# Idle TensorE products of 512 columns in place of 128 in an eight-core transformer kernel

### What does this kernel compute?

```python
m = silu(mod) @ w_ada + b_ada            # nine shifts, scales and gates
h = _ln(x) * (1 + sc_msa) + sh_msa
x = x + self_attn(h) * g_msa
h = _ln(x) * (1 + sc_mca) + sh_mca
x = x + topk_cross_attn(h, context) * g_mca      # softmax over the 16 largest scores of each query
h = _ln(x) * (1 + sc_mlp) + sh_mlp
x = x + (silu(h @ w_a + b_a) * (h @ w_b + b_b)) @ w_m2 * g_mlp
# second block: x_q = x, x_kv = ctx, its own weights
xq, xkv = ada_ln(x_q, t_vec), ada_ln(x_kv, t_vec)
x = x_q + softmax(q @ k.T / 4) @ v @ Wp + bp
```

### What does the change do?

The idle products are put together four at a time: one product of 512 columns, whose moving operand repeats the same 128 columns four times, takes the place of four of 128. A rest of one to three is one product of that many times 128 columns. The columns that are moved in each place stay the same in number. The 10 products of WARM become 3 (4, 4 and 2), 6 and 5 become 2 each, 2 and 3 become 1, 7 and 8 become 2, and 1 stays. In all, 44 products become 16: 28 fewer, each of which was two weight loads and two matmul passes.

```diff
--- before.py
+++ after.py
@@ -1148,8 +1148,11 @@
         def _(pe):
             def idle_products(d, t, count):
 
-                for _ in range(count):
-                    nc.tensor.matmul(d[:, 0:P], t, t, start=True, stop=True)
+                while count:
+                    wide = min(count, 4)
+                    nc.tensor.matmul(d[:, 0:P * wide], t, t.unsqueeze(1).broadcast_to([P, wide, P]), start=True,
+                                     stop=True)
+                    count -= wide
 
             pe.wait_ge(warm_ready, 1)
             idle_products(bank[BANKS - 1], warm, WARM)
```

### What does the profiler show before the change?

One profiled execution on the slowest core, in us unless ns is written; L12 is line 12 of the kernel. 1 busy time (PEld: TensorE's weight loads), 2 busy tenths in 40 slices (PEclk: granted clock), 3 DMA queues, 4 the chain that ended last, 5 costly groups with the idle time before them and its releaser, 6 DMA issues.

```text
span 114.3 us, 2849 instructions; the slowest of 8 cores (112.4 to 114.3 us)
## 1 busy us (share of the span) xinstructions
PE 101.1 (88%) x920; PEld 81.7 (71%) x920; DVE 82.8 (72%) x345; ACT 71.9 (63%) x237; POOL 38.2 (33%) x72
## 2 busy tenths in 40 slices
PE   6999999968999879699788899899699999798990
PEld 6999788737976556377468799658599778565650
DVE  0560799884829999999899999764506429999921
ACT  4005569996840499698559999730256622989950
POOL 5040302980403101597995915504120001211110
PEclk9999999999999999999999999999999999999999
DMA  1789999998999963120000000000000000000011
GB/s 41 175 259 289 324 317 167 202 325 288 357 354 330 315 249 68 32 95 3 6 0 0 6 6 0 0 0 0 6 0 0 0 0 0 0 6 0 0 46 46
DMA packets 5085, 12.32 MB, mean 108 GB/s; under 512 B 776, under 2 KB 1360, under 8 KB 4944
## 3 DMA queue, kind: packets, MB, share of 16 engines
q1 hardware_dynamic: 4928, 11.89, 34.7%
q10 hardware_dynamic: 144, 0.26, 0.6%
HBM read 11.89 MB, written 0.27 MB: 106 GB/s over the span
## 4 chain that ended last, share of the span: by engine, by line
PE 58%; ACT 26%; issue 5%; DVE 5%; POOL 4%; DVEq 0%; ACTq 0%; POOLq 0%
ACT probs L824 11%; PE bank L1247 8%; PE bank L1152 8%; PE bank L1368 8%; PE bank L1377 6%; PE bank L1323 6%; ACT probs_t L846 5%; PE bank L1262 4%; PE bank L1239 4%; PE bank L1359 4%; PE bank L1343 3%; POOL probs L712 3%; PE bank L1175 2%; ACT left L747 2%; PE bank L1216 2%
## 5 line engine op out<-in xcount | busy, mean ns | idle before, releaser
L824 ACT ACTIVATE probs<-bank,minus_max 128x128 f32<-128x128 f32 x64 | 20.9, 409 | 4.0 <-DVE minus_max L1011 4.0
L671 POOL TENSOR_TENSOR ln_rstd<-ln_mv,minus_half 128x1 f32<-128x1 f32 x10 | 5.6, 557 | 34.3 <-DVE ln_mv L966 34.2
L1323 PE MATMUL bank<-ident,probs 128*128 128x128 f32 x96 | 14.5, 278 | 2.0 <-POOL probs L712 1.1
L1368 PE MATMUL bank<-h_t_S,w_m 128*128 128x128 f32 x128 | 14.9, 276 | 1.1 <-ACT h_t_S L765 1.1
L846 ACT COPY probs_t<-bank 128x512 f32<-128x512 f32 x24 | 13.8, 618 | 2.9 <-PE bank L1323 2.7
L1368 PEld LDWEIGHTS bank<-h_t_S,w_m 128*128 128x128 f32 x128 | 14.5, 192 | 1.3 <-issue 1.3
L1323 PEld LDWEIGHTS bank<-ident,probs 128*128 128x128 f32 x96 | 10.6, 141 | 5.7 <-issue 4.1
L765 ACT ACTIVATE h_t_S<-bank,mod_all 128x128 f32<-128x128 f32 x16 | 6.4, 462 | 11.4 <-DVE mod_all L926 5.9
L1152 PE MATMUL bank<-ident 128*128 128x128 f32 x68 | 9.4, 282 | 2.1 <-ACT probs L824 0.9
L712 POOL TENSOR_TENSOR probs<-probs,left 128x512 f32<-128x512 f32 x7 | 9.9, 1416 | 3.1 <-ACT left L747 2.9
L1011 DVE TENSOR_REDUCE minus_max<-bank 128x4 f32<-128x512 f32 x16 | 10.3, 677 | 0.7 <-PE bank L1262 0.6
(11 more groups left out here) (131 smaller groups left out, 216.5 us busy)
## 6 DMA issues: line engine op xcount, KB each, us to landing
w_m<-in_w_m1a SPq DMA_DIRECT2D x1, 1024.0 KB, 20.0
w_m<-in_w_m1b SPq DMA_DIRECT2D x1, 1024.0 KB, 22.9
w_m<-in_w_m SPq DMA_DIRECT2D x1, 1024.0 KB, 21.1
bias_rows<-in_bias_rows SPq DMA_DIRECT2D x1, 640.0 KB, 14.3
w_qkv<-in_w_qk_S SPq DMA_DIRECT2D x1, 512.0 KB, 7.4
w_kv_X<-in_w_kv_X SPq DMA_DIRECT2D x1, 512.0 KB, 9.5
w_mods_X<-in_w_mods_X SPq DMA_DIRECT2D x1, 512.0 KB, 10.9
w_mods_C<-in_w_mods_C SPq DMA_DIRECT2D x1, 512.0 KB, 15.8
```

What stands on the lines that cost most here:

```text
L824: e = nc.scalar.activation(probs[:, n, i], src[i], ACT.Exp, bias=minus_max[:, n, i:i + 1], accum_out=None if k == "X" else sums[:, n, at:a ...
L1323: e = nc.tensor.transpose(d[:, P * j:P * j + P], probs[:, n, SLOTS * g + j], ident[:])
L1368: e = nc.tensor.matmul(d[:, P * j:P * j + P], w_m1[:, c, at:at + P], h_t["M"][:, n, c], start=(c == 0), stop=(c == CK - 1))
```

### How fast was the old version?

| | |
|---|---|
| time, median of 2 runs | 117.37 us (115.31 and 119.43) |
| profiled execution, its own time | 116.11 us |
| its span, slowest core (core 3) | 114.3 us |
| spans of the other cores | 112.4 to 113.5 us |
| PE busy, matmul passes | 101.1 us (88%), 920 |
| DVE / ACT / POOL busy | 82.8 / 71.9 / 38.2 us |
| passes of idle products (L1152) | 20 on zeros, 68 on ident |
| chain of waits: PE / ACT / issue | 58% / 26% / 5% |
| chain of waits: L1152 | 8% |

### What was expected?

PE's unbroken chain until about 15 us and a possible instruction stall set the end: idle blocks give 0.2 to 0.4 us, slowest core 113.2 or 114.0, plus 1.8, makes 115.0 to 115.8; predicted 115.4 us, range 113.9 to 118.0.

### Did it help?

Change in run time: -0.48%.

The kernel after takes 115.28 us (median of 43 runs), before on the same chips 116.25 us (median of 42 runs). The ratio of the comparable executions is 0.9952, 95% interval 0.9933 to 0.9970: a gain of about 0.56 us (0.0048 x 115.9, the median of the compared executions of before). It is small but clear of noise.

A forecast was written before the change was run, and what follows sets the result against it.

The forecast's parts named there:

- the case without a stall: Core 3 loses its 0.95 us stand and ends near 113.0 us; the slowest core takes 113.2, the kernel 115.0.
- the case with one: Core 3 keeps its 0.95 us stand in the middle of one product and ends at 114.0 us; the kernel takes 115.8.
- the first 20 passes: Idle block at the start of PE's chain, 4.64 us: wide products would take 4.35, giving 0.3 back, part lost again behind.
- The stall belongs to the instruction stream: Core 3's 0.95 us stand looks like a late fetch of PE's instructions; about 56 fewer ahead of it move its place.
- It is late because of the weight loads: The suspected late fetch of PE's instructions, 0.95 us on core 3, was placed while the weights stream in.
- The blocks of 12 and 10 idle passes: Idle blocks on PE's unbroken early chain, 1.34 and 1.12 us: each gives back 0.03 to 0.05 us, moving everything behind.
- the one at 48 us: The idle block at 48.6 us on the chain gives back 0.03 us, part of a sum of 0.2 to 0.4.
- The slowest core: If the stall is gone, the kernel's end is set by a core that had 113.5 us and now takes 113.2.
- The other side: The fetch boundary lands among quickly consumed short passes; all cores stall there twice, 1 to 2 us more, about 117.5 us.

### Why was the prediction right, and where one of its terms was not?

The kernel took 115.28 us where 115.4 us (113.9 to 118.0) was forecast, a change within 2%: before 116.25, ratio 0.9952. The main cause of the gain is a stall that went away, not cheaper idle products. On two of eight cores of before, TensorE stood 0.95 us near 25 us in the middle of one product, for nothing that the profile shows; in the profiled execution of after no core does. With only the first ten idle products put together, which takes 28 instructions out ahead of that place and shortens nothing (the next product starts at 5.46 us either way), the kernel took 115.32 us, 0.9919 of before (0.9887 to 0.9950). With only the others put together it took 115.17 us, 0.9954 (0.9917 to 0.9992). Each half gives about the whole. Of the cores of compared executions, 25 of 208 took 113.9 us or more before and 2 of 248 after, while the median core stayed at 113.0 to 113.1 us. Nor is it an earlier rise of TensorE's pace: in the run with only the first ten put together the first real product started at 4.97 to 5.47 us, by the core, before at 4.84 to 5.47.

That 115.4 lies so near is in part luck: it is the middle between 115.0 us, forecast for the case without a stall, and 115.8, for the case with one. The stall went, and the 0.3 us that was forecast for the first 20 passes did not come, which puts the sum back up to 115.3.

Point by point:

- **The stall belongs to the instruction stream, and moves with the number of instructions.** Right. With the wide products kept and the number of passes ahead of it restored, one core of eight stalled again, for 0.43 us between the same two passes, though 4 us later in time. In the traces queue q8 moves seven packets of kind instruction, 0.11 MB in all, 16 KB each; the first starts at 22 and 23 us on the two cores that stall, and at 15 to 21 us on the six that don't. Over all profiled executions, 64 cores, the pass at that place started 1.05 to 1.54 us after the end of this packet on the three cores that stalled, and 1.67 us or more after it on the other 61. That the queue carries TensorE's own instructions is inferred from this; no row says it. The Trainium skill (Runtime: NRT & Kernel Launch, Instruction fetch mechanics) says that an engine's instructions are refilled in blocks of 16 KiB, 256 instructions; the packets agree in size. The same section calls the cost of crossing a block mostly hidden; here it was hidden on six cores of eight and 0.95 us on the other two.
- **It is late because of the weight loads.** The prediction said "while the weights stream in". With the loads from the modulations of the cross-attention X on held back until about 16 us and TensorE's program untouched, the first packet started between 14 and 16 us on seven cores of eight, and no core stalled; but held loads then came up to 0.7 us late for TensorE on five cores, and the time was 1.0009 of before. With the hold set later the kernel took 115.35 us, ratio 0.9974 with an interval that contains 1 (0.9938 to 1.0009); 4 of its 96 cores took 113.9 us or more, and 15 of the 136 of before that ran beside it. That the loads delay the packet is shown by the trace; that the hold makes the kernel faster is not.
- **The blocks of 12 and 10 idle passes give 0.03 to 0.05 us each, the one at 48 us 0.03, and all of it moves the end.** Right for the lengths of the blocks, 1.34 to 1.30, 1.12 to 1.08 and 0.94 to 0.91 us, and wrong for the end. Behind the block of 10 the next product started 1.22 us after the block's first pass in both kernels. Two cores at the same pace and without a stall, one of before and one of after, start the block at 48 us at 47.80 both, and end at 113.52 and 113.50 us: about 0.02 us in all, where 0.2 to 0.4 was forecast for the blocks together.
- **The first 20 passes give 0.3 us.** Wrong, and the largest term that failed: they gave 0.00, 4.64 us both times. The forecast divided the length of the block by its passes (4.64 / 20 = 0.232 us) and took half of the fast pace per column, 1.70 ns, as the cost of a wide one. But a block's length in the chain reaches past the start of the next product. From start to start, the next product came at 5.47 us with 20 narrow passes and with 6 wide ones: 4.43 us for 2,560 columns, 1.73 ns a column in both. These runs show nothing to give back.
- **The slowest core.** 113.2 us was forecast for the case without the stall, 113.5 measured: the difference of 0.3 us is the size of that same term. The core that ends last is now the one whose TensorE keeps its slow pace longest: core 5, where the eight passes of the first modulations take 1.71 us (0.89 on the cores that are faster by then), against core 2 of the same execution with a span of 112.0 us.
- **The other side**, two stalls on all cores, did not happen; no profiled execution had more than two of eight cores with a stall. But one of the 31 compared executions of after took 116.13 us, with one core at 114.3 us and all others at most 113.5, as a stall would make it. No profile of that execution exists, so this is a reading: the change makes the stall rare rather than impossible.

Of the 0.56 us, the blocks thus explain about 0.02. The stall of 0.95 us, in those executions in which it falls on a core that is slow to begin with, is of the size of the rest: 14 of 26 executions of before lie at 115.82 us or above, 2 of 31 of after above 115.5. The lower group of before (median 115.31 us) lies 0.12 us above the median of after (115.19); what that is, whether stalls on early cores or chance, stays open.

### What carries over to other kernels?

When an engine stands in the middle of a group that waits for nothing, on some cores and not on others, compare the cores: if the place is the same in the program, list the packets of kind instruction and see whether the first comes last on the cores that stood. Then a few instructions more or less ahead of the place can be worth more than what the instructions themselves cost: here about 0.5 us against 0.02. Fewer bytes in flight when the block is fetched took the stall out of the trace too, but here no gain in time was shown for it. And read the cost of one pass from start to start of its neighbours, not from the length of a block.

### What was not expected of the hardware?

- A float32 pass of 64 columns is no cheaper than one of 128 while TensorE is at its slow pace: 0.218 us over 28 passes of 64 and 6 of 128 columns, 0.215 over 40 of 64, and 0.222 over 20 of 128. From 128 columns on the columns decided: 6 wide passes with the same 2,560 columns took the same 4.43 us.
- At the fast pace 128 columns took 0.112 us a pass and the blocks of 512 and 256 columns 1.30 and 1.08 us for 1,536 and 1,280 columns, which is 0.85 ns a column in place of 0.875. From the start of the first block to the next product it is 1.29 us, 0.84 ns a column, on a core that is fast by then.
- The pace doubled at different times: 4.0 to 7.3 us before and after, by the core, but only 11.7 to 14.8 us when 40 passes of 64 columns stood first, though these followed each other without a gap. The granted clock in the profile's windows reads 1.00, that is 2.4 GHz, through all of this, while the rows of the early passes show half the later pace. That 1.00 is no measurement: the kept traces hold no record of the clock for the slow stretch. Their first record, at 1.00, starts where the pace of the passes doubles (6.40 us on core 3 of before, 7.27 on core 5 of after, 14.21 on core 4 with the 40 passes), and the view counts what is not recorded as full clock. Here the pace is read from the starts of the passes.
- A block of instructions is not usable as soon as its packet ends. On the cores that stalled TensorE went on 1.05 us (core 0 of before), 1.54 us (core 3 of before) and 1.39 us (in the run with the number of passes restored) after the end of the packet, and no core that came to that place 1.67 us or more after it had to wait. Where that time goes no trace here shows.
